# Front of a fused graph-network kernel: a layer norm in two parts, four staging tiles, starts turned by TensorE

## The edit

The first 16 tiles of x have a load, sums, a root and a normalised h of their own; TensorE can turn these as soon as they are there. The first five weights are counted on the semaphore of that load, the others (issued after the first root) on one whose wait stands at the end of the front. There are four staging tiles in place of two. The index work begins with pair 5 in place of pair 1. The starts are turned into one row by four products with the identity, from which VectorE reads them; the store and the load through HBM are gone.

```diff
+STAGES_REL = 4
+FIRST_T = 16
+INDEX_FROM = 5
+EARLY_WEIGHTS = 5
...
+        rel_stage = [t.rearrange("p (r d) -> p r d", r=R) for t in (ld_all[:, at:at + R * TW], ld_all[:, at + R * TW:at + 2 * R * TW],
+                                                                    ld_all[:, 2 * at:2 * at + R * TW], arena[:, loop_at:loop_at + R * TW])]
...
-            sp.dma_start(x[:, 0:WHOLE, :], A["x"][0:WHOLE * P, :].rearrange("(t p) d -> p t d", p=P)).then_inc(s("x_loaded"), 16)
+            sp.dma_start(x[:, 0:FIRST_T, :], A["x"][0:FIRST_T * P, :].rearrange("(t p) d -> p t d", p=P)).then_inc(s("first_loaded"), 16)
+            sp.dma_start(x[:, FIRST_T:WHOLE, :], A["x"][FIRST_T * P:WHOLE * P, :].rearrange("(t p) d -> p t d", p=P)).then_inc(s("x_loaded"), 16)
...
-            sp.wait_ge(s("var_ready"), 1)
+            sp.wait_ge(s("var_ready"), 2)
             early_load(0)
...
-                             rel_stage[t % 2]).then_inc(s(f"rel_stored{t % 2}"), 16)
-                if t == STARTS_AFTER:
-                    sp.wait_ge(s("setup"), SETUP["chunks_ready"])
-                    sp.dma_start(starts_dram.rearrange("(t p) -> p t", p=P), first_chunk_i[:], allow_slow_non_contiguous=True).then_inc(s("starts_moved"), 16)
-            sp.wait_ge(s("starts_moved"), 16)
-            sp.dma_start(starts, starts_dram[0:WORDS * PACK].rearrange("(a n) -> a n", a=1)).then_inc(s("starts_moved"), 16)
+                             rel_stage[t % STAGES_REL]).then_inc(s(f"rel_stored{t % STAGES_REL}"), 16)
...
-            for dst_ap, src_ap in small:
+            for dst_ap, src_ap in small[0:EARLY_WEIGHTS]:
+                act.dma_start(dst_ap, src_ap, allow_slow_non_contiguous=True).then_inc(s("first_loaded"), 16)
+            rstd(1, slice(0, FIRST_T))
+            for dst_ap, src_ap in small[EARLY_WEIGHTS:]:
                 act.dma_start(dst_ap, src_ap, allow_slow_non_contiguous=True).then_inc(s("small_loaded"), 16)
...
-            rstd(1)
+            rstd(2, slice(FIRST_T, NT))
             for pair in range(PAIRS):
...
-                        if half == 0 and u >= 2:
-                            act.wait_ge(s(f"rel_stored{u % 2}"), u // 2 * 16)
+                        if half == 0 and u >= STAGES_REL:
+                            act.wait_ge(s(f"rel_stored{u % STAGES_REL}"), u // STAGES_REL * 16)
...
-            v.wait_ge(s("x_loaded"), 32)
-            layernorm(1, G, h, NT).then_inc(s("setup"), 1)
+            def first_layernorm(n, at):
+
+                link(v.reduce_sum(mean[:, at], x[:, at, :], axis=AX.X))
+                link(v.tensor_scalar(mean[:, at], mean[:, at], 1.0 / D, None, ALU.mult))
+                link(v.tensor_tensor(G[:, at, :], x[:, at, :], stat(mean, at), ALU.subtract))
+                link(v.tensor_tensor(h[:, at, :], G[:, at, :], G[:, at, :], ALU.mult))
+                v.reduce_sum(var[:, at], h[:, at, :], axis=AX.X).then_inc(s("var_ready"), 1)
+                v.wait_ge(s("std_ready"), n)
+                link(v.reciprocal(var[:, at], var[:, at]))
+                link(v.tensor_tensor(G[:, at, :], G[:, at, :], stat(var, at), ALU.mult))
+                return v.tensor_scalar(G[:, at, :], G[:, at, :], 0.0, None, ALU.max)
+
+            v.wait_ge(s("first_loaded"), 16 * (EARLY_WEIGHTS + 1))
+            first_layernorm(1, slice(0, FIRST_T)).then_inc(s("setup"), 1)
             v.wait_ge(s("setup_mm"), 1)
...
+            v.wait_ge(s("x_loaded"), 32)
+            first_layernorm(2, slice(FIRST_T, NT)).then_inc(s("setup"), 1)
...
-            v.wait_ge(s("starts_moved"), 32)
...
-                link(v.tensor_copy(digits, starts))
+                link(v.tensor_copy(digits, bank[7][0:1, 0:WORDS * PACK]))
...
-            pe.wait_ge(s("small_loaded"), 16 * len(small))
+            pe.wait_ge(s("first_loaded"), 16 * (EARLY_WEIGHTS + 1))
...
             def node_T(b):
-                pe.wait_ge(s("hT_ready"), b) if b else pe.wait_ge(s("setup"), SETUP["h_ready"])
+                pe.wait_ge(s("setup"), SETUP["h_ready" if b * BT >= FIRST_T else "h_first"])
+                if b:
+                    pe.wait_ge(s("hT_ready"), b)
...
-                    if pair and index < 5 * len(groups):
+                    if pair >= INDEX_FROM and index < 5 * len(groups):
                         index_work(index)
                         index += 1
             assert index == 5 * len(groups)
+            pe.wait_ge(s("small_loaded"), 16 * (len(small) - EARLY_WEIGHTS + 3))
             pe.wait_ge(s("setup"), SETUP["verdict_ready"])
+            pe.wait_ge(s("idx_read"), 5 * len(groups))
+            for t in range(4):
+                pe.matmul(bank[7][0:1, t * P:(t + 1) * P], chunk_starts[:, t:t + 1], ident[:], start=True, stop=True)
             pe.matmul(bank[6][:, 0:1], ones[:], verdict[:, 3:4], start=True, stop=True).then_inc(s("setup_mm"), 1)
```

More of the change, by code:

```diff
@@ L69 @@
 PIECE_TILES = [(side, u0, min(u0 + QT, HI - side)) for side in range(2) for u0 in (0, QT)]
-STARTS_AFTER = 40
+STAGES_REL = 4
+FIRST_T = 16
+INDEX_FROM = 5
+EARLY_WEIGHTS = 5
 EARLY = 2
@@ L140, in build @@
         adjacency_piece = adjacency.rearrange("(m o p g) f -> p m o (g f)", o=4, p=P, g=HG)
-        starts_dram = dram("starts_dram", [4 * P], i32)
         ident = sb("ident", [P, P])
@@ L242, in build @@
         digits = work[0:1, at:at + WORDS * PACK]
-        starts = digits.bitcast(i32)
         packed = work[0:1, at + WORDS * PACK:at + WORDS * (PACK + 1)].bitcast(i32)
@@ L295, in build @@
         first_chunk, last_chunk = sb("first_chunk", [P, 4]), sb("last_chunk", [P, 4])
-        first_chunk_i = sb("first_chunk_i", [P, 4], i32)
+        chunk_starts = sb("chunk_starts", [P, 4])
         verdict = sb("verdict", [P, 4])
@@ L312, in build @@
         at = RING // 2 * (TW + 1)
-        rel_stage = [ld_all[:, at + i * R * TW:at + (i + 1) * R * TW].rearrange("p (r d) -> p r d", r=R) for i in range(2)]
-        assert 2 * R * TW <= at
+        loop_at = 4 * (NCT // 2) + 4 * 8 * D
+        rel_stage = [t.rearrange("p (r d) -> p r d", r=R) for t in (ld_all[:, at:at + R * TW], ld_all[:, at + R * TW:at + 2 * R * TW],
+                                                                    ld_all[:, 2 * at:2 * at + R * TW], arena[:, loop_at:loop_at + R * TW])]
+        assert 2 * R * TW <= at and 2 * at + R * TW + 14 * WL // 2 <= 2 * NT * D and loop_at + R * TW + 7 * WL // 2 <= 3 * ROWS_W
         at, pair_hot, pair_in = 0, [], []
@@ L340, in build @@
         S = {}
-        SETUP = {"padded": 1, "h_ready": 2, "v_sd_ready": 3, "idx_cast": 4, "dst_ready": 7, "chunks_ready": 8, "verdict_ready": 9, "flag1_ready": 10, "starts_packed": 11}
+        SETUP = {"padded": 1, "h_first": 2, "v_sd_ready": 3, "h_ready": 4, "idx_cast": 5, "dst_ready": 8, "verdict_ready": 9, "flag1_ready": 10, "starts_packed": 11}
         LATE = {"dense0": 1, "dense1": 2, "sums_wanted": 3}
@@ L413, in _ @@
             sp.dma_start(l3_pos[:, 0:NSB * SB_K].rearrange("p (s k) -> p s k", k=SB_K),
-                         A["src"][0:NSB * SB].rearrange("(s p k) -> p s k", p=P, k=SB_K)).then_inc(s("l3_src_loaded"), 16)
+                         A["src"][0:NSB * SB].rearrange("(s p k) -> p s k", p=P, k=SB_K)).then_inc(s("small_loaded"), 16)
             rest = slice(NSB * SB, NSB * SB + REST_K * P)
-            sp.dma_start(l3_pos[:, NSB * SB_K:NSB * SB_K + REST_K], A["src"][rest].rearrange("(p k) -> p k", k=REST_K)).then_inc(s("l3_src_loaded"), 16)
+            sp.dma_start(l3_pos[:, NSB * SB_K:NSB * SB_K + REST_K], A["src"][rest].rearrange("(p k) -> p k", k=REST_K)).then_inc(s("small_loaded"), 16)
             sp.dma_start(l3_pos[0:REST_TAIL, NSB * SB_K + REST_K:NSB * SB_K + REST_DMAS], A["src"][NSB * SB + REST_K * P:E].rearrange("(p k) -> p k", k=1),
-                         allow_slow_non_contiguous=True).then_inc(s("l3_src_loaded"), 16)
+                         allow_slow_non_contiguous=True).then_inc(s("small_loaded"), 16)
             def he_load(piece, q):
@@ L533, in _ @@
                 sp.wait_ge(s("adjacency_ready"), 1)
+                sp.sem_inc(s("sums_cleared"), 1)
             with sp.Else():
@@ L538, in _ @@
                 sp.wait_ge(s("l0_zeroed"), 16 * n)
-                sp.sem_inc(s("l0_go"), 1)
+                sp.sem_inc(s("sums_cleared"), 1)
                 load_sums(0)
@@ L553, in l3_add_pass @@
                 sp.wait_ge(s("l3_zeroed"), 16 * nz)
-                sp.sem_inc(s("l3_go"), 1)
+                sp.sem_inc(s("sums_cleared"), 1)
                 sp.wait_ge(s("raw3_ready"), 1)
@@ L703, in _ @@
             flag1 = pool.value_load(flags[0:1, 0:1], min_val=0, max_val=1)
-            for q in range(2):
-                pool.wait_ge(s(f"rel_stored{q}"), 16 * len(range(q, SRC_T, 2)))
+            for q in range(STAGES_REL):
+                pool.wait_ge(s(f"rel_stored{q}"), 16 * len(range(q, SRC_T, STAGES_REL)))
             with pool.If(flag1):
@@ L727, in _ @@
             with pool.Else():
-                pool.wait_ge(s("l0_go"), 1)
```

(47 more changed lines are left out.)

## The computation

```
h = jnp.maximum(_layernorm(x, axis=-1), 0.0)
x = x + _L0_gnn_ref(h, edge_attr_64, src, dst, edge_type_16, W_shared, W_attn, W_rel)
# in _L0_gnn_ref
Z = h @ W_shared.T ;  ze = he @ W_shared.T
a = Z[src] @ Wa_s.T + ze @ Wa_e.T + Z[dst] @ Wa_d.T
H_all = jnp.einsum('ni,rio->nro', h, W_rel)        # the relation table
msg = H_all[src, rel] * a
out = jax.nn.relu(jax.ops.segment_sum(msg, dst, num_segments=N_NODES))
```

## Baseline

| | |
|---|---|
| median of 3 runs | 4443.97 us |
| profiled execution | 4421.07 us |
| its span | 4419.3 us |
| PE / DVE / ACT / POOL busy | 65% / 62% / 34% / 70% |
| granted TensorE clock, whole span | 0.819 |
| 40 to 50, 50 to 60 us | 0.82, 0.66 |
| 60 to 80, 80 to 100 us | 0.74, 0.94 |
| 100 to 150, 150 to 200 us | 0.67, 0.60 |
| DMA share, 100 to 150, 150 to 200 us | 0.47, 0.58 |
| table store, issue to landing | 3.5 us (median), 520 KB |

### One profiled run, no edit

How to read it: one execution, slowest core, us unless ns; L and a number is a source line. 1 busy time by engine, 2 the same in 40 slices (tenths; PEclk the granted TensorE clock), 3 DMA queues, 4 the chain that set the end, 5 groups by cost and what they waited for, 6 DMA issues and landing times. The chain is left out here.

```text
span 4419.3 us, 78774 instructions
## 1 busy us (share of the span) xinstructions
PE 2882.8 (65%) x18292; PEld 1681.0 (38%) x18293; DVE 2759.5 (62%) x9833; ACT 1519.0 (34%) x3741; POOL 3081.3 (70%) x3186
## 2 busy tenths in 40 slices
PE   4477777777777777777717684666959478144417
PEld 2144444444444444444403342333424234144304
DVE  5489988888898889888953312414141231766627
ACT  2234444443444444444422222121312212488301
POOL 2277777777777777777777777775677757777770
PEclk8589999989999999899958796785979579577557
DMA  6555544544554455554428684670959247366423
GB/s 179 157 136 111 106 106 107 110 102 103 110 107 106 103 107 106 106 111 101 83 70 293 219 316 154 216 262 22 342 189 321 94 162 276 116 222 221 130 58 82
DMA packets 674867, 665.48 MB, mean 151 GB/s; under 512 B 526438, under 2 KB 548821, under 8 KB 674741
## 3 DMA queue, kind: packets, MB, share of 16 engines
q1 hardware_dynamic: 357397, 476.35, 33.4%
q0 software_dynamic: 100064, 110.65, 12.7%
q10 hardware_dynamic: 217280, 77.10, 6.9%
HBM read 465.02 MB, written 195.50 MB: 149 GB/s over the span
## 5 line engine op out<-in xcount | busy, mean ns | idle before, releaser
L743 POOL DMA_INDIRECT l_sorted<-arena,l_pos x1499 | 1486.2, 991 | 535.6 <-issue 456.3
L717 POOL DMA_INDIRECT ld_all<-rel_table,rel_and_z x1564 | 1493.4, 955 | 511.1 <-issue 406.8
L1873 PE MATMUL bank<-hid_T 128*128 128x400 f16 x2346 | 847.8, 362 | 508.8 <-DVE arena L1413 421.4
L1874 PE MATMUL bank<-hid_T 128*128 128x384 f16 x2346 | 830.3, 354 | 0.0
L1404 DVE TENSOR_SCALAR hid_T<-count_key,hid_T 128x400 f16<-128x400 int16 x2346 | 622.2, 333 | 19.5 <-PE bank L1878 12.9
L807 ACT CAST ld_all<-bank 128x400 fp8e4<-128x400 f32 x391 | 192.5, 492 | 1124.4 <-DMA adjacency<-ld_all 941.2
L1873 PEld LDWEIGHTS bank<-hid_T 128*128 x2346 | 239.3, 102 | 746.2 <-issue 591.2
L1961 PE MATMUL bank<-ld_all 128*128 128x512 fp8e4 (+1 forms) x1950 | 429.9, 380 | 75.5 <-DVEq L1316 72.9
L1878 PE MATMUL bank<-ld_all,arena 128*32 x4692 | 426.0, 232 | 0.0
L1961 PE MATMUL bank<-rel_and_z,ld_all 128*128 128x512 fp8e4 (+1 forms) x1872 | 394.3, 367 | 0.7 <-DMA rel_and_z<-adjacency 0.7
L1878 PEld LDWEIGHTS bank<-ld_all,arena 128*32 128x32 f32 x4692 | 317.4, 112 | 170.4 <-issue 126.1
(11 more groups left out here) (307 smaller groups left out, 4255.0 us busy)
## 6 DMA issues: line engine op xcount, KB each, us to landing
ld_all<-adjacency SPq DMA_DIRECT2D x144, 832.0 KB, 6.5
rel_and_z<-adjacency SPq DMA_DIRECT2D x144, 832.0 KB, 6.6
l_sorted<-zeros SPq DMA_DIRECT2D x156, 424.0 KB
arena<-in_edge_attr SPq DMA_DIRECT2D x195, 256.0 KB
adjacency<-ld_all ACTq DMA_DIRECT2D x391, 104.0 KB
ld_all<-l_sorted SPq DMA_DIRECT2D x33, 949.0 KB, 6.0
rel_table<-ld_all SPq DMA_DIRECT2D x49, 520.0 KB, 3.5
ld_all<-rel_table,rel_and_z POOLq DMA_INDIRECT x1564
```

Of the source, the lines that this page charges most:

```text
L717: pool.indirect_dma_start(ring[:, c % RING, 0:TW], None, rel_table, bass.IndirectOffsetOnAxis(ap=rel_i[:, c:c + 1], axis=0)).then_inc(s(f" ...
L743: pool.indirect_dma_start(l3_sorted, bass.IndirectOffsetOnAxis(ap=l3_pos[0:parts, n * SB_K + k:n * SB_K + k + 1], axis=0), rows16[q][0:par ...
L1873: pe.matmul(b0[:, 0:w0], low[:, 0:P], pair_hot[q % 2][:, k, 0:w0], start=k == 0, stop=k == CG - 1)
L1874: pe.matmul(b1[:, 0:GW - w0], low[:, P:2 * P], pair_hot[q % 2][:, k, 0:GW - w0], start=k == 0, stop=k == CG - 1)
```

## On the chip

New time over old: 0.9855, so faster.

The changed kernel takes 4384.84 us (median of 5 runs, 4355.69 to 4386.25), the kernel before beside it 4441.66 us (4430.74 to 4446.36). The ratio is 0.9855 (95% interval 0.9834 to 0.9877): 1.45% or 64 us faster (55 to 74); the two medians alone are 57 us apart. The profiled execution took 4355.69 us, the shortest of the five by 24 us; its span is 4354.0 us.

What follows compares the result with a forecast made beforehand. The table loop was taken as the only path to the first gather. Loop start 7, loop length 33, VectorE's chain -3 and starts 3 summed to 40 us off 4444: 4404 us, range 4390 to 4424.

Steps and rivals of the forecast that it cites:

- start of the table loop: ScalarE's first copy, at 35.06 us before, was to come at 27 to 28 us: 7 us saved.
- length of the loop: Table loop: 122 to 130 us in place of 161, including 10 us behind the starts' store: 33 us saved.
- VectorE's chain, through later than the loop: VectorE's work before the first gather was to end near 150 us, eating perhaps 3 us of the gain.
- from the flag to the first gather: Starts were to reach VectorE about 1 us after the flag, not 4.9; partly hidden, 3 us saved.
- the front is the only path to the first gather: Table loop, 35 to 196 us: everything after starts when it is through, so its saving shifts the rest rigidly.
- the waits for stores hold the loop: In the table loop ScalarE waits 93.8 us for stores; four stages and no starts' store take this away.
- half and half: Table loop: blocks of about 11.5 us at low clock and 7.7 at high, mixed equally, plus 13 us index work.
- The index work from pair 5 on: In the table loop: the delay makes VectorE's chain later, costing perhaps 3 us; in the slower case (chance 0.02), 4446 us.

Runs made afterwards that it cites:

- the same filled: Kernel before with four staging tiles alone, plus six products with unused results where TensorE waits for ScalarE; ratio 0.9882 to the kernel before.

## Looking back

### Why the forecast was right in direction and too small

The forecast was 4404 us, 40 us less, with a range of 4390 to 4424. Measured were 4384.84 us, 64 us less by the ratio (55 to 74). The main cause is the table loop: with four staging tiles ScalarE no longer waits for stores (2.9 us in place of 93.8), TensorE keeps its full clock from 30 to 110 us, and the loop takes 91.4 us in place of 161.9. The forecast's sum, and what the marks of the two traces give for each term (us earlier at the first gather):

| term | forecast | measured |
|---|---|---|
| start of the table loop | 7 | 3.2 |
| length of the loop | 33 | 70.5 |
| VectorE's chain, through later than the loop | -3 | -11.2 |
| from the flag to the first gather | 3 (for the starts) | 1.3 |
| sum | 40 | 63.8 |

- **That the front is the only path to the first gather, and the rest shifts with it: it holds as far as can be seen.** Over all the kernels measured the gain in time lies within 10 us of the gain at the first gather (12 us for 14.8 with two tiles, 64 for 63.8 with the change). The stretch behind the first gather scatters by up to 24 us from trace to trace, so no finer test was possible.
- **That the waits for stores hold the loop: right, and it is most of the gain.** With two tiles put back the first gather was at 186.5 us instead of 137.5, and only 0.27% of the 1.45% were left; with four tiles alone in the kernel before it was at 155.2 us, 46 us earlier than in that kernel.
- **The loop's length, forecast as 122 to 130 us: the step that failed.** It was made of "half and half" of blocks (two pairs of node tiles each) of 11.5 us at the low clock and 7.7 us at the high one, and 13 us of index work. The granted clock that the kernel before showed (0.60 to 0.94 of full speed in its loop) was carried over to the new loop. But it was in good part a product of the waits that the change removes: over the loop it was 0.71 before, 0.77 with two tiles in the changed kernel, and 0.97 with four. A block without index work took 6.5 us and not 7.7, and the index work added about 6 us in all and not 13. Six added products in TensorE's waits, with four tiles alone, showed that the clock is a cause: with them the loop was 100.6 us, without them 115.4. The Trainium skill, "TensorE: Matmul & The Clock Gate", section "HAM oscillation — how this bites in real kernels", describes a kernel whose short pieces of TensorE work each start slow behind a wait for a DMA. By that account a loop that loses such waits gets its clock back as well; the traces agree, with 0.74 of the clock at 60 to 80 us before and 1.00 after.
- **The forecast's own figures at the full clock would have been right, in part by luck.** Some 12 blocks of 7.7 us and 13 us of index work make about 106 us for the loop; the same sum then gives about 4382 us, outside the stated range. That comes near 4384.84 because a loop taken too long (106 us and not 91) makes up for a start and a VectorE chain taken too lightly.

Neither the waits nor the clock alone would have brought this. Single blocks of the table loop show it:

| | low clock | high clock |
|---|---|---|
| two staging tiles put back | 11.56 us (at 0.60) | 11.35 us (at 0.94, with added products and index work) |
| four staging tiles | 10.65 us (at 0.55, index work from pair 3) | 6.51 us (at 1.00, the change) |

At the low clock four tiles save about 1 us a block, and the high clock with two tiles saves next to nothing; together they save 5.

- **The index work from pair 5 on.** The forecast took it for a possible loss, since it makes VectorE later. Against pair 1 it is a gain of 8 us: from pair 1 on TensorE stands 4.9 us for VectorE's casts, its clock falls to 0.76 from 50 to 70 us, and the first gather is at 145.5 us. It is not the best choice: from pair 3 on the first gather was 2.8 us earlier than with the change, though the clock fell near 99 us and the loop was 6 us longer.
- **The start, forecast 7 us earlier: 3.2 us.** ScalarE's loop stands behind the root of the other 36 tiles, at 31.61 us and not at 27 to 28. VectorE began only at 12.38 us, when the relation weights were there, normalised the first 16 tiles until 20.2 us and then took 10.6 us for the sums of the others. Still, one norm over all tiles, with the rest of the change left in, makes the first gather 8.2 us later, because pair 5 and with it the first turned indices come 6.6 us later. A part of that is ScalarE's issue of weight loads in that kernel, and how large it is was not tried.
- **The starts: right in kind.** They reach VectorE 1.2 us behind the flag in place of 4.9. With them through HBM again the first gather was 5.0 us later and the starts 7.2: a store of 2 KB in the sync engine's queue kept ScalarE 8.8 us in a wait for the table stores behind it. But the clock had fallen in that kernel before the store was issued, which cost 4.2 us of its loop; by an estimate from the marks the store and the load are worth only some 1.6 us at the first gather.
- **VectorE's chain, forecast to end near 150 us just under the loop's end: right that it is the next limit, wrong in the figure.** It ends at 134.4 us and the loop at 123.2, so VectorE is now the last, by 11 us. Its waits for TensorE's index work had gone down as well, from 43.7 us to 25.7.

Undone one at a time the parts cost 49.0 (two tiles), 8.0 (index work from pair 1), 8.2 (one norm) and 5.0 us (starts through HBM) of the first gather's 63.8. The sum is 70.2, or some 67 with the estimate for the starts, so they overlap by 3 to 6 us.

Only a part of the kernel's time could be told so: the stretch behind the first gather, in the main the same code in each, lies between 4216 and 4240 us from trace to trace, 17.9 us apart in two traces of the changed kernel whose first gathers agree within 0.1 us.

### What to carry to other kernels

A stage in which one engine waits for stores may hold down TensorE's clock too, and the low clock hides behind the wait until the wait is gone. When the wait is to be removed, size the new stage at the full clock as well as at the old one, and put both times into the range; the mean clock of the profile before is a result of the waits, not a property of the stage.

A small store with scattered 4-byte pieces was not small here for the stores behind it in its queue. Before a loss is put down to such a part, look whether the clock fell ahead of it. And put work that can be started early where its input is ready: started sooner it makes an in-order engine stand, and that engine's other work pays.

When a later part of the program scatters by more than the effect looked for, compare the time of a mark ahead of that part.

### What the runs showed of the hardware

- After 4.86 us of standing TensorE's eight products took 3.79 us in place of 2.09, the pace of its lower clock, 1.2 GHz.
- Shorter waits did not decide alone. At one place of the table loop, where each 6.5 us block also has a 1.6 us wait, TensorE waited 2.61 us (the change), 2.58 (its repeat), 2.62 (starts through HBM) and 2.69 us (index work from pair 3). In the first two the products kept their 1.99 to 2.09 us and the clock was 1.00; in the other two eight products took 3.79 us, and the clock was 0.54 and 0.60 in that block. In the change the clock fell later, at 118.35 us, behind a wait of 1.59 us. Which of these waits costs the clock stays open.
- Products without use can pay: 6 of them a block, 0.9 us together, took 14.8 us off a loop of 115.4 us. In another kernel they gained 1.0 us and left a stretch at 0.91 that had been at 1.00.
- With two tiles a block took 11.35 us at a clock of 0.94 and 11.56 us at 0.60. In the stretch of 60 to 80 us the change moved 327 GB/s with four tiles, and 166 with two.
- The store of 4 x 128 words of 4 bytes to HBM was followed by a wait of ScalarE for the stores behind it: 10.3 us in the kernel before, 8.8 and 8.7 us with four tiles alone and the same filled, 8.8 us with the starts through HBM. It has 2 KB and they have 520 KB each; in the change, without it, the longest wait for a store was 1.3 us.
